# A twelve-stage decoder on one core: side copies moved, a lag lengthened, a butterfly and a sum of squares handed to other engines, input and output in parts

## The edit

- L0A: the probabilities of a slot are turned three slots after their scores (two before), the values follow at odd slots, five after the scores (four before); ScalarE takes the exponentials one slot later in its program; the side steps V, O0, O1, oT and Y change places; the final scaling of the norm comes one slot later.
- L0X: ScalarE's part of a side step stands two slots earlier in its program; VectorE's part is split, the rest one slot later.
- L2A: GpSimd adds the four chunks of squares, and TensorE takes 2 products with the ones instead of 8.
- L3F: the third butterfly level goes from the matrix to VectorE; the transform's matmuls have 128 columns instead of 256, as many as before; the copy between is cut in two halves; the next input is turned before the transform.
- The input is loaded as a first sequence and a rest, the output stored by sequence as L3F finishes them.

```diff
 # L0A
-    SLOTS = range(U + PAIRS)
-    STEP_AT = {0: ("X", 1), 1: ("Q", 1), 2: ("K", 1), 3: ("O0", -1), 4: ("O1", -1), 5: ("oT", -1), 6: ("Y", -1), 7: ("V", 1)}
+    SLOTS = range(U + PAIRS + 1)
+    STEP_AT = {0: ("X", 1), 1: ("Q", 1), 2: ("K", 1), 3: ("V", 1), 4: ("O0", -1), 5: ("O1", -1), 6: ("oT", -1), 7: ("Y", -1)}
...
-                    if 0 <= s - 2 < U:
-                        turn(s - 2)
+                    if 0 <= s - 3 < U:
+                        turn(s - 3)
+                    if s % 2 and 0 <= s - 5 < U:
+                        values((s - 5) // 2)
                     if s in step_at:
                         pe_side(pe, step_at[s])
-                    if s % 2 == 0 and 0 <= s - 4 < U:
-                        values((s - 4) // 2)
...
-                    if s < U:
-                        exps(s)
-                    if 0 <= s - 2 < U:
-                        take_first(s - 2)
+                    if 0 <= s - 1 < U:
+                        exps(s - 1)
+                    if 0 <= s - 3 < U:
+                        take_first(s - 3)
 # L0X, ScalarE
-                    if s in step_at:
-                        act_side(a, step_at[s])
+                    for x in ([step_at.get(k) for k in (0, 1, 2)] if s == 0 else [step_at.get(s + 2)]):
+                        if x:
+                            act_side(a, x)
 # L0X, VectorE
                     if s - 1 in step_at:
                         vec_side(v, step_at[s - 1])
+                    if s - 2 in step_at:
+                        vec_side_rest(v, step_at[s - 2])
 # L2A
+        def pool_squares(g, t, ready):
...
+            g.tensor_tensor(sq[:, 0:2, :], sq[:, 0:2, :], sq[:, 2:4, :], ALU.add).then_inc(sq_half, 1)
+            g.wait_ge(sq_half, t + 1)
+            g.tensor_tensor(sqs[:], sq[:, 0, :], sq[:, 1, :], ALU.add).then_inc(sq_added, 1)
...
+                last = pe.matmul(c.bank(6)[:, u:u + 1], sqs[:, u * P:(u + 1) * P], c.ones[:, 0:1], start=True, stop=True)
 # L3F, TensorE
-                    pe.wait_ge(uT_ready, t + 1)
-                    for ch in range(FCH // 2):
-                        two = c.bank(5 + ch // 2)[:, (ch % 2) * 2 * P:(ch % 2 + 1) * 2 * P]
-                        pe.matmul(two, uT[:, ch, :], hx[:, 0:2 * P], start=True, stop=False)
-                        last = pe.matmul(two, uT[:, ch + FCH // 2, :], hx[:, P:3 * P], start=False, stop=True)
+                    for ch in range(FCH):
+                        if ch % 4 == 0:
+                            pe.wait_ge(uT_ready, 2 * t + ch // 4 + 1)
+                        last = pe.matmul(c.bank(5 + ch // 4)[:, (ch % 4) * P:(ch % 4 + 1) * P], uT[:, ch, :], w["h128"],
+                                         start=True, stop=True)
...
+                    if hadamard and s < NT:
+                        turn_inputs(s)
                     if hadamard and 2 <= s < NT + 2:
                         transform(s - 2)
                     if s >= LAG:
                         down(s - LAG)
-                    if s < NT:
+                    if not hadamard and s < NT:
                         turn_inputs(s)
 # L3F, ScalarE
-                        a.wait_ge(u_turned, s - 1)
-                        a.copy(flat(uT[:]), c.ps[:, 5:7, :].rearrange("p a b -> p (a b)")).then_inc(uT_ready, 1)
+                        for x in range(2):
+                            a.wait_ge(u_turned, 2 * (s - 2) + x + 1)
+                            a.copy(flat(uT[:, 4 * x:4 * x + 4, :]), c.bank(5 + x)).then_inc(uT_ready, 1)
 # L3F, VectorE
-                    for s in (1, 2):
+                    for s in (1, 2, 4):
 # start and end
+def store(core, sp, i):
+    sp.dma_start(core.out[:, i * TT:(i + 1) * TT, :], core.X[:, (i + 1) * TT:(i + 2) * TT, :]).then_inc(core.stored, 16)
...
                 sp.dma_start(core.const[:], const).then_inc(x_loaded, 16)
-                sp.dma_start(core.mask[:], mask).then_inc(x_loaded, 16)
+                sp.dma_start(core.X[:, TT:2 * TT, :], rows[:, 0:TT, :]).then_inc(x_loaded, 16)
                 load(sp, START)
+                sp.dma_start(core.X[:, 2 * TT:(SEQS + 1) * TT, :], rows[:, TT:, :]).then_inc(core.x_rest, 16)
+                sp.dma_start(core.mask[:], mask).then_inc(core.x_rest, 16)
```

More of the change, by code:

```diff
@@ L408, in pe_side @@
             if what == "X":
+                if i == 1:
+                    pe.wait_ge(c.x_rest, 32)
                 for k in range(KC):
@@ L563, in _ @@
                 for s in SLOTS:
-                    if s < U:
-                        exps(s)
-                    if 0 <= s - 2 < U:
-                        take_first(s - 2)
+                    if 0 <= s - 1 < U:
+                        exps(s - 1)
+                    if 0 <= s - 3 < U:
+                        take_first(s - 3)
+                    if s % 2 and 0 <= s - 5 < U:
+                        take_out((s - 5) // 2)
                     if s in step_at:
                         act_side(a, step_at[s])
-                    if s % 2 == 0 and 0 <= s - 4 < U:
-                        take_out((s - 4) // 2)
             @block.vector
@@ L598, in _ @@
                         maxima(s)
-                    if 0 <= s - 2 < U:
-                        take_second(s - 2)
+                    if 0 <= s - 3 < U:
+                        take_second(s - 3)
                     if s in step_at:
                         vec_side(v, step_at[s])
-                    i = s // PAIRS - 1
-                    if s % PAIRS == 7 and i >= 0:
+                    i = s // PAIRS - 2
+                    if s % PAIRS == 0 and i >= 0:
                         S.vec_norm_scale(v, i + 1, i)
@@ L766, in vec_side, with vec_side_rest @@
                 v(e.tensor_tensor(row[:], halves, over(w["bq"], TT), ALU.add), side_vec)
+            else:
+                e.wait_ge(xb_ready, i + 1)
+                v(e.tensor_tensor(c.R[:], Xb[:], halves, ALU.add), side_vec)
+        def vec_side_rest(v, x):
+            what, i = x
+            if what not in BY_VEC:
+                return
+            e = v.eng
+            if what == "Q+":
                 v(e.tensor_reduce(am[:], heads_of(flat(row[:]), 2 * HEADS), AX.X, ALU.max, apply_absolute_value=True))
@@ L771, in vec_side @@
             else:
-                e.wait_ge(xb_ready, i + 1)
-                v(e.tensor_tensor(c.R[:], Xb[:], halves, ALU.add), side_vec)
                 S.vec_norm_stats(v)
@@ L930, in _ @@
                 vec_side(v, steps[1])
+                vec_side_rest(v, steps[1])
                 for f in range(KC):
@@ L1218, in sublayer_ternary_ffn @@
         if hadamard:
-            hb = S.sb("hb", [P, F1024])
-            hx = S.sb("hx", [P, 3 * P])
+            hb = S.sb("hb", [P, 2, F1024])
             uT = S.sb("uT", [P, FCH, P])
@@ L1225, in sublayer_ternary_ffn @@
             "silu_ready", "gu_used", "hscale_ready", "hround_ready", "hiT_ready", "y_tile", "xscale_ready", "xround_ready")
-        last_sums_ready, = S.sem("last_sums_ready")
+        last_sums_ready, rows_done = S.sem("last_sums_ready", "rows_done")
+        last_stage = kind == "L3F"
         if norms:
@@ L1253, in _ @@
                         hq_turned[t % 2], 16)
+                    if last_stage and t >= 7 and t % 2:
+                        sp.wait_ge(rows_done, t - 5)
+                        store(c, sp, (t - 7) // 2)
+                if last_stage:
+                    for i in range(SEQS - 3, SEQS):
+                        sp.wait_ge(rows_done, TT * (i + 1))
+                        store(c, sp, i)
             @block.tensor
@@ L1287, in turn_hidden @@
                         last = pe.transpose(c.bank(5 + ch // 4)[:, (ch % 4) * P:(ch % 4 + 1) * P],
-                                            h[:, t % HB, ch * P:(ch + 1) * P], c.k["ident"])
-                    last.then_inc(u_turned, 1)
+                                            hb[:, t % 2, ch * P:(ch + 1) * P], c.k["ident"])
+                        if ch % 4 == 3:
+                            last.then_inc(u_turned, 1)
                 def transform(t):
-                    pe.wait_ge(uT_ready, t + 1)
-                    for ch in range(FCH // 2):
-                        two = c.bank(5 + ch // 2)[:, (ch % 2) * 2 * P:(ch % 2 + 1) * 2 * P]
-                        pe.matmul(two, uT[:, ch, :], hx[:, 0:2 * P], start=True, stop=False)
-                        last = pe.matmul(two, uT[:, ch + FCH // 2, :], hx[:, P:3 * P], start=False, stop=True)
+                    for ch in range(FCH):
[3 more added lines that the diff above has]
+                                         start=True, stop=True)
                     last.then_inc(had_made, 1)
@@ L1361, in round_hidden @@
                         a.wait_ge(hq_turned[t % 2], 16 * (t // 2))
[L1362 to L1366, removed]
+                    a.activation(hq[:, t % 2, :], x, ACT.Copy, scale=rq[:, t, 2:3]).then_inc(hround_ready, 1)
                 def prepare(m):
@@ L1498, in gate_times_up @@
```

(55 more changed lines are left out.)

## The program it belongs to

```python
x = _layernorm(x + _L0_attn_ref(x, ...))     # stage L0A: 16 heads of 16, softmax
x = _layernorm(x + _L0_xattn_ref(x, ...))    # stage L0X: 64 keys, heads quantized to int8
...
x = _layernorm(x + _L2_attn_ref(x, ...))     # stage L2A: linear attention, then
                                             #   attn * rsqrt(mean(attn**2) + 1e-5) * w @ Wo
...
x = _layernorm(x + _L3_ffn_ref(x, ...))      # stage L3F:
    gate, up = bitlinear(x, w_gate), bitlinear(x, w_up)
    h = silu(gate) * up                      # 1024 wide
    return bitlinear(fwht(h), w_down)        # Walsh-Hadamard transform over the 1024
```

## Baseline

| | us |
|---|---|
| time, median of 2 runs | 3632.88 (3632.85 to 3632.9) |
| the profiled execution's own time | 3638.49 |
| its span | 3636.7 |
| busy in the span: PE / DVE / ACT / POOL | 3035.0 / 2529.9 / 1882.7 / 474.5 |
| L0A, its slots and its start: 14.0 to 268.0 | 254.0, of it PE busy 226.58 |
| L0X, its slots: 306.7 to 606.0 | 299.3 |
| L2A, its steady part: 1834.0 to 2028.0 | 194.0 |
| L3F, its tiles: 3396.0 to 3624.0 | 228.0 |
| first matmul starts, on the arrival of the weights of L0A | 14.05 |
| the store of the output is issued | 3628.82 |

### One profiled run, no edit

How to read it: one execution, slowest core, us unless ns; L and a number is a source line. 1 busy time by engine, 2 the same in 40 slices (tenths; PEclk the granted TensorE clock), 3 DMA queues, 4 the chain that set the end, 5 groups by cost and what they waited for, 6 DMA issues and landing times. The chain is left out here.

```text
span 3636.7 us, 54875 instructions
## 1 busy us (share of the span) xinstructions
PE 3035.0 (83%) x16888; PEld 2215.2 (61%) x16888; DVE 2529.9 (70%) x8002; ACT 1882.7 (52%) x5735; POOL 474.5 (13%) x589
## 2 busy tenths in 40 slices
PE   7986564979999999775599855699999999998566
PEld 5663332756777778552277632377777777776354
DVE  4657776248888887668855489667767776765664
ACT  4556775115655555456422234466666666664332
POOL 0003111001111110221111100111111111111000
PEclk9996555989999999885699876799999999997687
DMA  1004556000000000101100131000000000000011
GB/s 62 1 1 99 109 108 160 12 15 1 1 1 1 1 1 1 44 33 24 40 1 1 48 119 29 24 1 1 1 1 1 1 1 1 1 1 36 9 21 41
DMA packets 192416, 96.22 MB, mean 26 GB/s; under 512 B 186112, under 2 KB 190336, under 8 KB 190464
## 3 DMA queue, kind: packets, MB, share of 16 engines
q1 hardware_dynamic: 192128, 92.73, 10.3%
HBM read 44.47 MB, written 2.10 MB: 13 GB/s over the span
## 5 line engine op out<-in xcount | busy, mean ns | idle before, releaser
L336 PE MATMUL ps<-s_weights_b,s_XT 128*128 128x512 f32 (+1 forms) x640 | 301.7, 602 | 17.8 <-ACT s_XT L749 7.1
L2292 ACT ACTIVATE L3A_probs<-L3A_masked,L3A_negmax 128x128 f32<-128x128 f32 (+1 forms) x512 | 233.1, 467 | 89.9 <-DVE L3A_negmax L2343 89.8
L2262 PE MATMUL ps<-s_weights_b,L3A_OT 128*128 128x256 f32 x1024 | 263.1, 380 | 0.0
L2215 POOL TENSOR_TENSOR L3A_rstd<-L3A_ve,s_mhalf 128x4 f32<-128x4 f32 x144 | 145.2, 1009 | 822.0 <-DVE L3A_ve L2175 822.0
L2343 DVE CUSTOM_DVE_ANT_0 L3A_masked<-ps,L3A_hidden,L3A_negrstd 128x128 f32<-128x128 f32 (+1 forms) x512 | 192.5, 414 | 86.2 <-PE ps L2234 75.2
L336 PE MATMUL ps<-s_weights_b,s_Xc 128*128 128x512 f32 x512 | 240.9, 593 | 0.0
L869 ACT ACTIVATE L0X_pf<-ps,L0X_bias,L0X_qscale 128x512 int16<-128x512 f32 x256 | 196.6, 784 | 79.0 <-DVE L0X_bias L902 78.6
L2140 ACT ACTIVATE s_oT<-ps 128x128 bf16<-128x128 f32 x576 | 151.8, 278 | 141.4 <-PE ps L336 140.6
L2199 DVE TENSOR_TENSOR L3A_rot<-ps,L3A_G 128x512 f32<-128x512 f32 x144 | 99.6, 692 | 177.6 <-ACT s_oT L2140 131.9
L899 DVE TENSOR_REDUCE L0X_negmax<-ps 128x2 f32<-128x1024 f32 x128 | 156.1, 1219 | 62.5 <-PE ps L813 61.6
L336 PEld LDWEIGHTS ps<-s_weights_b,s_XT 128*128 128x128 f32 x640 | 123.3, 211 | 102.5 <-issue 71.4
(11 more groups left out here) (524 smaller groups left out, 8301.6 us busy)
## 6 DMA issues: line engine op xcount, KB each, us to landing
s_weights_b<-w_L3A SPq DMA_DIRECT2D x1, 9984.0 KB, 26.9
s_weights_b<-w_L1A SPq DMA_DIRECT2D x1, 7936.0 KB, 21.2
s_weights_a<-w_L2F SPq DMA_DIRECT2D x1, 4224.0 KB, 13.4
s_weights_b<-w_L1F SPq DMA_DIRECT2D x1, 3840.0 KB, 11.8
s_weights_b<-w_L3F SPq DMA_DIRECT2D x1, 3136.0 KB, 11.4
s_weights_a<-w_L2A SPq DMA_DIRECT2D x1, 2898.0 KB, 10.8
s_weights_a<-w_L0F SPq DMA_DIRECT2D x1, 2176.0 KB, 10.1
s_X<-x SPq DMA_DIRECT2D x1, 2048.0 KB, 8.4
```

The lines of the kernel that those rows point to most:

```text
L336: last = pe.matmul(out, lhs(k), rhs(k), start=(k == 0), stop=(k == n - 1))
L2215: p.tensor_tensor(rstd[:, j, 4 * slot(g):4 * slot(g) + 4], src[:, j, :], c.mhalf[:, 0:4], ALU.pow).then_inc(pow_ready, 1)
L2262: last = pe.matmul(c.bank(3)[:, j * DM:(j + 1) * DM], OT[:, u % 4, j * P:(j + 1) * P], w["wo"][:, h, :], start=(h == 0 and j == 0), stop=( ...
L2292: last = a.activation(pr[:, u % 4, cols], ms[:, u % 2, cols], ACT.Exp, bias=nmx[:, h, j:j + 1], scale=-1.0, accum_out=sm[:, h, j:j + 1])
```

## A guess before measuring

It took VectorE to become L3F's limit and TensorE's work to be L2A's time; stage gains 38 + 22 + 12 + 8 + 10 = 90 us gave about 3543 us, stated as 3548 for possible VectorE waits, between 3510 and 3592.

## On the chip

Faster: a run takes 3.2% less time than it did.

The changed kernel took 3515.61 us (median of 2 runs, 3514.22 to 3517.0) against 3632.88; the ratio is 0.9677, with a 95% interval of 0.9636 to 0.9719. The spans of the two traces differ by 3636.7 - 3515.2 = 121.5 us.

A forecast was written before the change was run, and what follows sets the result against it.

The forecast's parts named there:

- the two large ones: The forecast's gains of 38 us in L3F and 22 us in L0X.
- L3F, forecast 38 us: L3F: shorter transform, copy by halves and earlier input turn leave VectorE the limit near 10.3 us per tile; 38 us gained.
- Waits of VectorE: L0X and L3F: gains may turn into waits of VectorE, so 3548 us was said where the sum gave about 3543.
- L0X, forecast 22 us: L0X: copies issued two slots earlier remove most of TensorE's 35.5 us wait for the copies of qT; 22 us gained.
- The opposite case: L0X: ScalarE stands at early copies for a waiting TensorE, 0.8 us in 128 slots, 102 us; time about 3645 us.
- L2A, forecast 12 us: L2A: the squares cost busy TensorE 1.97 us per sequence and now a quarter; 12 us gained.
- L0A, forecast 8 us: L0A: TensorE was idle 27 of 254 us, of which the longer lag may take 8 us.
- The two ends, forecast 10 us: Start and end: split load starts the first matmul some 5 us earlier, split store saves 5 us more at the end.

## Afterwards

### Why the prediction was right, and where it was too small

The prediction was 3548 us, a gain of 85; the measured 3515.6 us lies within its range of 3510 to 3592. The mechanisms were the right ones. Of its terms the two large ones were too small, by some three tenths of what was measured. The figures by stage are read from one trace of each kernel, and add up to 121.5 us, some 4 more than the times differ by.

**L3F, forecast 38 us, measured 52.6 us: the main cause.** Before, a tile took 13.15 us on average, around a chain in which every engine waited: turn, copy, transform, down projection, turn of the next input, gates, activations, rounding. Neither engine was full (from 3420 to 3603 us TensorE was busy 131 us of 183 and VectorE 110). The change shortened that chain in two places, by the narrower transform and by the order with the copy in halves, until VectorE's own work became the longer of the two, at 10.20 us in the steady tiles. The transform itself fell from 5.4 to 3.1 us on average, 2.3 less, within the 1.5 to 2.5 of the forecast, though the forecast took its length before as some 4.8 us from a tile in which it was 5.2.

VectorE had been forecast as the limit at 10.3 us per tile, and that this lies so near 10.20 is partly luck. The figures named for it, 8.5 us of work and two more passes of 0.6, make 9.7; no row gives the rest. The 8.5 is 136.23 us over 16 tiles, in a window that holds the setup of the stage too (in the steady stretch it was 7.9). A steady tile after the change shows VectorE busy for 9.71 of its 10.20 us, without a wait for another engine.

The size of the gain was off because the forecast put 38 us where its own two cycle times give 16 x (13.1 - 10.3) = 45, with no row for the difference, and because the first and last tiles, in which VectorE has less to do, ran at 8.2 to 9.7 us. Waits of VectorE, for which the forecast took another 5 us off its sum, hardly came: it waited 3.8 us for the transform in the whole stretch, before 59.3. The runs show what carried it: with the third butterfly level back in the matrix the 16 roundings lay 176.1 us apart, with the old order and the copy in one piece 174.5, with all of the change 144.8, in the kernel before 197.3. So the two parts give 21.2 and 22.8 us by themselves and some 30 on top of the other, 52.6 together. That this is 8.6 more than their sum is not explained by a run of its own; at hand is that the matmuls with 256 columns can't use the copy in halves, for with them TensorE waited 7.8 us for it and 0.2 with the change.

VectorE as the new limit is shown too: half of the transform's matmuls left out changed the time by nothing (3515.63 us), two of three butterfly levels left out made the roundings 9.4 us closer. But the other chain is right behind; a first reading of its room, 1.4 us between the end of the transform and VectorE's use of it, was wrong, for the chain closes later, at the rounding, where 0.1 to 0.2 us was left.

**L0X, forecast 22 us, measured 31.5 us.** The step was right: TensorE stood 35.5 us for ScalarE's copies of qT, since ScalarE, working in order, reached the copy only after the exponentials of slots that TensorE had long passed; and those stops then starved VectorE (61.6 us of waits for scores before, 31.4 after) and ScalarE (76.5 us of waits for VectorE's biases, 44.5 after). With the copies alone back at their old slots, the exponentials spanned 297.0 us again, with them moved 265.8, and VectorE's wait was back at 61.4 us. The forecast took two thirds of that one wait for the gain. That the gain comes near the whole of it is partly chance: all of TensorE's waits for ScalarE's side copies went, 62.0 us with those for oT and the turned rows, and its waits for the exponentials grew from 31.9 to 61.0 us, which leaves 32.9 of a gain of 31.5. With VectorE's step in one piece again the exponentials spanned 269.6 us, so splitting it is worth 3.8 us at most. The opposite case, ScalarE standing at a copy that TensorE hadn't made yet, for 102 us, didn't occur: ScalarE stood 2.6 us in all for TensorE's side steps, and TensorE's longest wait for an exponential is 2.1 us.

**L2A, forecast 12 us, measured 15.6 us.** TensorE was busy 192 of 194 us, so the work that it lost, three quarters of the 16 instructions per sequence, came off the time: a round took 24.52 us before and 23.20 after, and the last, shorter one 2.7 us less, together some 12 us, as forecast. Some 3 us of the rest are of another kind. Two rounds of the trace before took 26.06 and 26.07 us: in each the granted clock fell to 0.50, the 1.2 GHz level, for some 3 us soon after the squares, with TensorE busy throughout. In the seven traces with the squares on GpSimd the clock is 1.00 in all of the steady part. Whether the squares set this off, no run shows; the execution with that trace was 5.6 us above the median of its kernel, so it may be of that execution alone.

GpSimd's two sums take 1.27 and 0.73 us per sequence, and nobody waited for them until the last one. The Trainium skill, GPSIMD Engine Reference, section "Engine selection", calls GpSimd about twice as slow as VectorE in elementwise operations of two inputs; the trace agrees, with 1.27 us here for 128 x 512 against 0.69 us on VectorE in L3F.

**L0A, forecast 8 us, measured 9.9 us**, the setup of L0X with it. TensorE's busy time is the same, the stretch is shorter (windows from the first matmul, before and after):

```profile
14.05:268.00 253.95, 226.58 (x2041) 163.13 (x2041) 149.59 (x333) 135.88 (x385) 14.94 (x15) 0.99 0.02 6
```

```profile
9.92:254.00 244.08, 226.19 (x2041) 162.04 (x2042) 151.22 (x333) 140.33 (x385) 14.91 (x15) 0.98 0.04 13
```

ScalarE waited 89.6 us for VectorE's maxima before and 3.6 us after, since its exponentials now come a slot later; instead it waits for the turned probabilities, 54.1 us where it was 2.1. At most TensorE's idle 27.4 us could be won, and 9.5 of it was. No run undid this part alone, so how it divides between the lag and the new order of the side steps stays open.

**The two ends, forecast 10 us, measured 10.6 us**: the first matmul comes 4.1 us earlier, and from the last rounding to the end it is 6.5 us less, with 256 KB left to store and not 2048. In the six runs that start from the changed kernel the first matmul came at 9.2 to 9.9 us, as here; no run put either end back.

### What to carry to other kernels

When no engine of a stage is full, look for the chain that goes around once per tile, and price each cut in it; two cuts that both lay on it added up here (21.2 and 22.8 us alone, 52.6 together), until another engine's own work was longer. The room that a cut leaves is read where the chain closes, not at the first consumer that happens to be late. And on an engine that works in order, put the small copy that another engine waits for ahead of the long work that nobody needs yet.

### What the runs showed of the hardware

The transform in L3F has half the columns, but took 3.32 us in one tile of the changed kernel against 5.2 in one of the kernel before, not half. With the granted clock at 1.00 throughout it took 2.05 and 3.71 us. The clock accounts for the 3.32; windows of the changed kernel over one tile (length, busy time of PE, PEld, DVE, ACT, POOL, then the granted clock):

```profile
3425.00:3426.60 1.60, 1.16 (x10) 0.92 (x11) 1.53 (x4) 0.97 (x2) 0.00 (x0) 0.81 0.54 78
3426.60:3428.30 1.70, 1.70 (x10) 1.70 (x9) 1.67 (x4) 0.47 (x2) 0.00 (x0) 0.50 1.18 82
3428.30:3430.00 1.70, 1.70 (x12) 1.68 (x12) 1.67 (x4) 0.00 (x0) 0.00 (x0) 0.67 0.48 162
3430.00:3432.00 2.00, 1.95 (x14) 1.22 (x14) 1.86 (x7) 0.18 (x1) 0.00 (x0) 1.00 0.00 0
3432.00:3433.50 1.50, 0.58 (x3) 0.09 (x1) 1.47 (x4) 1.32 (x3) 0.00 (x0) 1.00 0.00 0
3433.50:3435.00 1.50, 0.00 (x0) 0.00 (x0) 1.36 (x6) 1.36 (x2) 0.54 (x1) 1.00 0.00 0
3435.00:3436.80 1.80, 1.19 (x10) 0.99 (x11) 1.69 (x5) 0.99 (x3) 0.00 (x0) 0.85 0.32 65
3436.80:3438.50 1.70, 1.70 (x10) 1.70 (x10) 1.67 (x4) 0.47 (x2) 0.00 (x0) 0.50 0.46 86
```

TensorE rests 2.6 us between the gates and the next turn, with 1.00 still shown; behind the turn it gets 0.50, that is 1.2 GHz, through the first half of the transform, and 1.00, 2.4 GHz, for the gates. The windows show two tiles running, the second like the first. In the kernel with less work on VectorE (two of its three butterfly levels left out) some transforms fell wholly into the high level, as this one:

```profile
3426.80:3429.40 2.60, 2.47 (x23) 2.27 (x22) 1.68 (x6) 1.22 (x3) 0.00 (x0) 1.00 0.53 101
```

There its 16 instructions took 2.05 us. The Trainium skill, TensorE: Matmul & The Clock Gate, Part 1, says that the throttled state is the default and that activity releases it; the trace agrees, with 0.50 behind the rest and 1.00 behind the transform. The rest alone doesn't settle it: in the kernel before, two tiles in a row had a rest of 2.33 us ahead of the turn; the first one's transform ran at 1.00 and took 3.71 us, the second one's began at 0.50 and took 5.2.

With VectorE as the limit the low clock costs nothing here: leaving out half of these matmuls didn't change the time. Where TensorE's chain is the limit it does cost. With less work on VectorE the steady tiles took 8.3 us where the transform took 2.05, and 9.6 to 9.9 where it took 3.1 to 3.7; in the kernel before, the tiles with a transform of 3.7 us took 9.5 to 11.6 us, the others 12.3 to 14.6.
